# States read in place by the output products, and y, powers and GLU weights in new layouts

## What was changed

The copies into `carry` are gone. The output products take `states` itself as weights, in tiles of 32 rows by 64 columns, eight a group instead of four of 64 by 64. For that `states` is laid out with the chunk innermost, so that the scan's operands step by 64 elements, and the tables hold real and imaginary halves of a channel in the same rows, which lets one transfer save what eight did, in runs of 1 KB instead of 512 bytes. `y` is stored as one row for each chunk, in runs of 4 KB, by two transfers for each 16 channels, and the row of a chunk has the channels in another order, so the rows of `glu_WT` are put into that order in DRAM in the projection. The GLU stage reads `y` in runs of 512 bytes instead of 2 KB.

```diff
+Y_PAD = 1152
@@ project_and_powers
-                    dve.wait_ge(pw_saved[s], 16 * 2 * Q * (b // 2))
+                    dve.wait_ge(pw_saved[s], 16 * (b // 2))
...
-            for q in range(Q):
-                for m in range(2):
-                    rows = slice(rows_of(q, m), rows_of(q, m) + N)
-                    eng.dma_start(powers_d[groups, rows, q // 2].rearrange("g n j -> n g j"),
-                                  table[N * q:N * q + N, :, m]).then_inc(saved, 16)
+            eng.dma_start(powers_d[groups].rearrange("g r m j -> r g (m j)"),
+                          table.rearrange("p g m j -> p g (m j)")).then_inc(saved, 16)
...
+                for h in range(2):
+                    sp.dma_start(glu_w_d.rearrange("(n h r) c -> h n r c", h=2, r=8)[h],
+                                 glu_WT.rearrange("(n r h) c -> h n r c", h=2, r=8)[h]).then_inc(glu_laid, 16)
@@ convolve
-        states = sb("states", [P, XR, CH, 2, BG])
+        states = sb("states", [P, XR, 2, BG, CH])
-        carry = sb("carry", [P, CR, 2, CH, PAIR])
...
-                                last = nc.tensor.matmul(xp[rows, n % 2, at:at + CH], v[:, n % 2, j, q // 2, of:of + N],
+                                last = nc.tensor.matmul(xp[rows, n % 2, at:at + CH], v[:, n % 2, j, m, rows],
...
-                        if j == 0:
-                            pe.wait_ge(carry_ready, n + 1)
-                        for pair in range(2):
-                            for h in range(2):
-                                of = rows_of(pair * 2 + h, 0)
+                        if j == 0 and n % PAIRS == 0:
+                            pe.wait_ge(scan_op, SCAN_OPS * (CH - 2) * (n // PAIRS + 1))
+                        for m in range(2):
+                            for q in range(Q):
+                                pair, h = divmod(q, 2)
+                                rows = slice(N * q, N * q + N)
                                 last = nc.tensor.matmul(yp[CH * h:CH * h + CH, slot, pair, k],
-                                                        carry[of:of + CH, n % CR, pair, :, j],
-                                                        pg_out[of:of + CH, r, pair], start=False, stop=True,
-                                                        skip_group_check=True, tile_position=(of, CH * h))
+                                                        states[rows, n // PAIRS % XR, m, g % BG, :], pg_out[rows, r, m],
+                                                        start=False, stop=(m == 1), skip_group_check=True,
+                                                        tile_position=(N * q, CH * h))
...
-                def spread(n):
...
-                    to = s.y[k * channels:(k + 1) * channels, :].rearrange("(k h) (c p) -> k (h c) p", h=2, p=P)
-                    act.dma_start(to.rearrange("k r p -> r k p"), y_s[:, k % YS].rearrange("r j i p -> r (j i) p")
-                                  ).then_inc(y_saved[k % YS], 16)
+                    to = s.y[:, k * channels * P:(k + 1) * channels * P].rearrange("c (h r) -> h c r", h=2)
+                    for h in range(2):
+                        act.dma_start(to[h], y_s[CH * h:CH * h + CH, k % YS].rearrange("r j i p -> r (j i p)")
+                                      ).then_inc(y_saved[k % YS], 16)
...
-                    nc.vector.tensor_tensor(scan_a[:, :, :], same, S[:, c], ALU.mult).then_inc(scan_op, 1)
+                    nc.vector.tensor_tensor(scan_a[:, :, :], same, S[:, :, :, c], ALU.mult).then_inc(scan_op, 1)
...
@@ glu_and_gate
-                    sp.dma_start(y_t[:, n % YR], s.y[k * P:(k + 1) * P, b * BT:(b + 1) * BT]).then_inc(y_loaded[n % YR], 16)
+                    sp.dma_start(y_t[:, n % YR].rearrange("p (c t) -> p c t", c=TB),
+                                 s.y[b * TB:(b + 1) * TB, k * P * P:(k + 1) * P * P].rearrange("c (p t) -> p c t", t=P)
+                                 ).then_inc(y_loaded[n % YR], 16)
...
+                sp.wait_ge(s.glu_laid, 32)
-                    sp.dma_start(glu_stage[:, k], glu_WT[k * P:(k + 1) * P, :]).then_inc(glu_w_loaded[k], 16)
+                    sp.dma_start(glu_stage[:, k], s.glu_w[k * P:(k + 1) * P, :]).then_inc(glu_w_loaded[k], 16)
@@ s4d_glu_and_gated_ffn
-    s.y = scratch("y_d", (D, L))
+    s.y = scratch("y_d", (CH, D * P + Y_PAD))
+    s.glu_w = scratch("glu_w_d", (D, 2 * D))
```

More of the change, by code:

```diff
@@ L61, in hold @@
     eng.sem_inc(passed, 1)
-def rows_of(q, m):
-    return N * ((q % 2 ^ q // 2) * 2 + m)
 def three_pass(nc, out_, pairs, lhs, rhs, first=True, last=True):
@@ L78, in three_pass, with project_and_powers @@
     return done
-def project_and_powers(nc, s, x_rev, in_WT, in_b, log_dt, C_re, C_im, log_A_real, A_imag, D_skip, u,
+def project_and_powers(nc, s, x_rev, glu_WT, in_WT, in_b, log_dt, C_re, C_im, log_A_real, A_imag, D_skip, u,
                        scan_same, scan_cross, tap_weights, skip):
     ident, minus_half, powers_d = s.ident, s.minus_half, s.powers
+    glu_w_d, glu_laid = s.glu_w, s.glu_laid
     with ExitStack() as ctx:
@@ L231, in pool_powers @@
                 if b >= 1:
-                    pool.wait_ge(pq_saved, 16 * 2 * Q * b)
+                    pool.wait_ge(pq_saved, 16 * b)
                     hold(pool, pool_passed)
@@ L509, in _ @@
                     for m, sign in enumerate((1.0, -1.0)):
-                        to = rows_of(q, m)
-                        ins = nc.vector.tensor_scalar(tap_weights[to:to + N, q // 2, :, q], root_b[N * q:N * q + N, m],
+                        ins = nc.vector.tensor_scalar(tap_weights[N * q:N * q + N, m, :, q], root_b[N * q:N * q + N, m],
                                                       sign, None, ALU.mult)
@@ L625, in _ @@
                 for i in range(2):
-                    sp.wait_ge(pw_saved[i], 16 * 2 * Q * ROUNDS // 2)
+                    sp.wait_ge(pw_saved[i], 16 * ROUNDS // 2)
             @block.gpsimd
@@ L674, in _ @@
                     pool_powers(pool, n // 8, n % 8 // 2)
-                pool.wait_ge(pq_saved, 16 * 2 * Q * POOL_ROUNDS)
+                pool.wait_ge(pq_saved, 16 * POOL_ROUNDS)
         nc.clear_and_free_semaphores(semaphores)
@@ L690, in convolve @@
         sb, ps, sem = tensors(nc, s, ctx)
-        XR, IR, OR, TR, PAIR, CR, YR, YS = 2, 8, 5, 3, 2, 2, 2, 2
+        XR, IR, OR, TR, PAIR, YR, YS = 2, 8, 5, 3, 2, 2, 2
         PAIRS = BG // PAIR
-        states = sb("states", [P, XR, CH, 2, BG])
+        states = sb("states", [P, XR, 2, BG, CH])
         pg_in = sb("pg_in", [P, IR, 2, P])
@@ L714, in convolve @@
         taps_loaded = [sem(f"taps_loaded{i}") for i in range(TR)]
-        taps_cleared, cleared, carry_ready = sem("taps_cleared"), sem("cleared"), sem("carry_ready")
+        taps_cleared, cleared = sem("taps_cleared"), sem("cleared")
         v_turned, v_ready, x_ready, x_kept = (sem(n) for n in ("v_turned", "v_ready", "x_ready", "x_kept"))
@@ L815, in take_in @@
                                 rows = slice(N * q, N * q + N)
-                                of = rows_of(q, m)
-                                last = nc.tensor.matmul(xp[rows, n % 2, at:at + CH], v[:, n % 2, j, q // 2, of:of + N],
+                                last = nc.tensor.matmul(xp[rows, n % 2, at:at + CH], v[:, n % 2, j, m, rows],
                                                         u[:, (n * PAIR + j) * Q + q, :],
@@ L902, in keep_x @@
                     if b >= XR:
-                        act.wait_ge(carry_ready, n - XR * PAIRS + 1)
+                        act.wait_ge(out_used, (n - XR * PAIRS + 1) * PAIR)
                     if turns_taps(n):
@@ L907, in keep_x @@
                         last = nc.scalar.activation(
-                            states[:, b % XR, 1:CH, m, g:g + PAIR],
-                            xp[:, n % 2, 0:PAIR * 2 * CH].rearrange("p (j m c) -> p m c j", j=PAIR, m=2)[:, m, 0:CH - 1],
+                            states[:, b % XR, m, g:g + PAIR, 1:CH],
+                            xp[:, n % 2, 0:PAIR * 2 * CH].rearrange("p (j m c) -> p m j c", j=PAIR, m=2)[:, m, :, 0:CH - 1],
                             ACT.Copy, scale=(1.0, -1.0)[m])
@@ L961, in keep_y @@
                     if k >= YS:
-                        act.wait_ge(y_saved[k % YS], 16 * (k // YS))
+                        act.wait_ge(y_saved[k % YS], 32 * (k // YS))
                     elif k == 0:
@@ L979, in _ @@
                 for b_in, b_out in PHASES:
-                    if b_out is not None:
-                        for i in range(CR):
-                            spread(b_out * PAIRS + i)
                     for i in range(PAIRS):
@@ L987, in _ @@
                                 keep_y(n // 2)
-                            if i + CR < PAIRS:
-                                spread(n + CR)
-                            if n % 2:
                                 save_y(n // 2)
@@ L1004, in _ @@
                 for i in range(YS):
-                    act.wait_ge(y_saved[i], 16 * ((last - i) // YS + 1))
```

(19 more changed lines are left out.)

## What the kernel has to compute

```python
# x: 8192 tokens x 512 channels. S4D: 32 complex states a channel
u = swap(layernorm(x) @ in_W.T + in_b)
K = exp(dtA[:, :, None] * arange(L))          # powers of one step of each state
k = 2 * einsum('hn,hnl->hl', Ceff, K).real    # the kernel of each channel
y = causal_convolution(u, k) + u * D_skip
z = einsum('oh,bhl->bol', glu_W, gelu(y)) + glu_b
a, g = split(z);  out = (a * sigmoid(g)) @ out_W.T + out_b + layernorm(x)
x = x + layernorm(out)
...                                           # then a feed-forward part with mixed experts
```

## Where the time went without the edit

| | us |
|---|---|
| median of 3 runs | 1945.66 (1945.56 to 1984.79) |
| profiled execution, its own time | 1944.52 |
| its span, slowest core (all: 1914.7 to 1942.7) | 1942.7 |
| TensorE busy in the span | 1566.8 (81%) |
| VectorE busy | 1265.6 (65%) |
| ScalarE busy | 851.3 (44%) |
| GpSimd busy | 537.8 (28%) |

### One profiled run, no edit

How to read it: one execution, slowest core, us unless ns; L and a number is a source line. 1 busy time by engine, 2 the same in 40 slices (tenths; PEclk the granted TensorE clock), 3 DMA queues, 4 the chain that set the end, 5 groups by cost and what they waited for, 6 DMA issues and landing times. The chain is left out here.

```text
span 1942.7 us, 29621 instructions; the slowest of 8 cores (1914.7 to 1942.7 us)
## 1 busy us (share of the span) xinstructions
PE 1566.8 (81%) x10181; PEld 1186.0 (61%) x10181; DVE 1265.6 (65%) x3265; ACT 851.3 (44%) x1860; POOL 537.8 (28%) x678
## 2 busy tenths in 40 slices
PE   3998666467777767478999999999999994388797
PEld 3776555354444433266777777777777773276675
DVE  4888999069253440147666776767776663989994
ACT  5997554245656656442333333333333221222222
POOL 1324555300000000004444344444444441122313
PEclk9999888697888777678999999999999997587888
DMA  3223454565878777687433433444443302799991
GB/s 88 76 72 97 121 135 109 144 161 142 212 202 219 209 209 229 200 189 202 130 131 130 130 130 130 136 135 136 140 137 126 123 7 82 252 297 310 306 310 52
DMA packets 209869, 308.31 MB, mean 159 GB/s; under 512 B 24048, under 2 KB 119024, under 8 KB 209720
## 3 DMA queue, kind: packets, MB, share of 16 engines
q1 hardware_dynamic: 155072, 266.65, 45.5%
q10 hardware_dynamic: 53240, 35.59, 6.7%
q0 software_dynamic: 1408, 4.18, 0.9%
HBM read 268.36 MB, written 106.94 MB: 193 GB/s over the span
## 5 line engine op out<-in xcount | busy, mean ns | idle before, releaser
L1450 POOL TENSOR_TENSOR rstdc<-varc,minus_half 128x1 f32<-128x1 f32 x192 | 153.2, 798 | 869.1 <-DVE varc L1314 869.1
L76 PE MATMUL zp<-g_hi,gw_hi 128*128 128x512 f32 x512 | 209.1, 408 | 29.2 <-DVE gw_lo L1413 25.2
L76 PE MATMUL zp<-g_lo,gw_hi 128*128 128x512 f32 x512 | 205.0, 400 | 0.0
L76 PE MATMUL zp<-g_hi,gw_lo 128*128 128x512 f32 x512 | 204.9, 400 | 0.0
L852 PE MATMUL yp<-taps,u 128*64 128x128 f32 x1024 | 147.1, 420 | 35.4 <-DMA taps<-kernel_d 34.1
L1794 DVE SCALAR_TENSOR_TENSOR mixed<-expert,gate,mixed 128x1024 f32<-128x1024 f32 x112 | 164.2, 1466 | 8.0 <-DMA expert<-tw_d 1.1
L953 ACT ACTIVATE carry<-states 32x126 f32<-32x126 f32 x512 | 158.2, 309 | 25.3 <-PE yp L861 13.6
L1017 DVE TENSOR_TENSOR scan_a<-scan_same,states 128x64 f32<-128x64 f32 x248 | 55.8, 225 | 171.8 <-ACT states L907 163.4
L1259 ACT ACTIVATE hp<-hp,gate_bias 128x512 f32<-128x512 f32 x64 | 42.4, 662 | 254.8 <-PE hp L76 254.8
L1235 ACT ACTIVATE work<-zp,half_bias 128x512 f32<-128x512 f32 x64 | 44.0, 688 | 198.0 <-PE zp L76 198.0
L76 PEld LDWEIGHTS zp<-g_hi,gw_hi 128*128 128x128 f32 x512 | 98.4, 192 | 51.1 <-DVE gw_lo L1413 25.4
(11 more groups left out here) (267 smaller groups left out, 4019.6 us busy)
## 6 DMA issues: line engine op xcount, KB each, us to landing
expert<-tw_d SPq DMA_DIRECT2D x128, 512.0 KB, 5.5
taps<-kernel_d SPq DMA_DIRECT2D x64, 512.0 KB
tw_d<-in_TW1T SPq DMA_DIRECT2D x64, 512.0 KB, 5.4
tw_d<-in_TW2T SPq DMA_DIRECT2D x64, 512.0 KB, 6.6
pg_in<-powers_d SPq DMA_DIRECT2D x64, 256.0 KB, 6.2
pg_out<-powers_d SPq DMA_DIRECT2D x128, 128.0 KB, 9.3
y_d<-y_s ACTq DMA_DIRECT2D x32, 512.0 KB, 14.7
y_t<-y_d SPq DMA_DIRECT2D x64, 256.0 KB, 6.5
```

The costliest lines, as they stand in the source:

```text
L76: done = nc.tensor.matmul(out_, a, b, start=(first and k == 0 and m == 0), stop=(last and k == pairs - 1 and m == 2))
L1450: nc.gpsimd.tensor_tensor(rstdc[:, which, i], varc[:, which, i], s.minus_half[:, :], ALU.pow).then_inc(root[which], 1)
```

## Forecast, written ahead of the run

Loads of taps seemed to set the pace with output alone, while TensorE was fullest where input and output mix. The terms 1945.7 - 41 - 8 + 5 + 3 + 2 gave about 1907 us, between 1868 and 1950 us.

## On the chip

The edit hardly moved the run time (+0.49%).

| | before | changed |
|---|---|---|
| median, us | 1946.43 | 1959.57 |
| ratio to before | | 1.0049 (95% interval 1.0028 to 1.0071) |
| profiled execution, its own time | 1944.52 | 1960.91 |
| its span, slowest core | 1942.7 | 1958.7 |

A forecast was written before the change was run, and what follows sets the result against it.

The forecast's parts named there:

- The gain of 41 us: Convolution: TensorE's 24.2 us of waiting for copies vanishes and about half its 34.1 us for taps; together -41 us.
- the end of the projection: Projection's end: two saves replace sixteen that took 17.7 us to issue, so the last powers come earlier; -8 us.
- The longer runs of `y`: Convolution's output: y leaving in 4 KB instead of 512 B pieces returns about half of TensorE's 34.1 us tap wait.
- The scan: Convolution: values 256 bytes apart slow the scan; only the first batch's, about 49 us, is on the path; +3 us.
- The relaid weights: GLU stage: y loads in 512 B pieces under a full TensorE, together with the reordered weights, cost +2 us.
- the four row quarters: Convolution's carry products: quarters side by side keep the old 71.2 us in all; doubled instructions add 5 us.

## Review

### Why the prediction was wrong

The main cause of the outcome: the loads pace the convolution's output, so taking ScalarE's copies away gave back far less there than forecast, while two things that came with their removal cost time, a slower scan (8 us) and `y` stored in another form (7 us). With the scan's operands contiguous again the ratio to before fell from 1.0049 to 1.0009, with `y` stored as before to 1.0011; each of these differences is only just clear of the noise. With the scan, the store, the products and the GLU weights all as before, and the copies still gone, the kernel was 17 us faster than before (0.9912).

**The gain of 41 us (24 from TensorE's waits for the copies, 17 from its waits for taps) did not come; this is the step that failed.** Both were read as idle time that goes when its cause goes, while they were mostly slack under one pace, that of the loads. With half of each load of taps left out, output alone fell from 154.9 to 118.1 us and the phases with input and output side by side from 204.3 to 158.1; TensorE hardly waited for taps any more (2.5 us instead of 38.8) and had become the limit, busy for 19.6 of 20 us. With the copies gone and the scan, the weights, the products and `y` as they were, these two kinds of phase took 349.5 us together against 350.7 before, and TensorE's wait for taps had grown from 34.1 to 47.1 us. That was in the one execution that was traced; in the time the 17 us stand against 32 forecast for the copies and the end of the projection, and some 10 of the 17 are in no trace. So the copies were worth some 14 us at most by these figures (the 10, and 3.8 that the trace shows from the first scan operation to the last carry product), give or take 6 for the noise, and not 24. The prediction had said that the loads of taps seem to set the pace; it should have followed that work taken from ScalarE can then hardly shorten the step, but for the first step of the phase. There the wait for copies was 7.2 us once before (in all, times, longest):

```profile
PE yp L861 <- ACT carry L953: 24.2, 6, 7.2
```

The contiguous scan without copies showed 2.6 us there (first scan operation to first carry product, 51.6 to 49.0).

**The longer runs of `y` were to speed the loads; the new store slowed them.** With `y` back in 512-byte runs and one transfer the ratio fell from 1.0049 to 1.0011, and the cores moved 222.5 instead of 213.5 GB/s with output alone. The two DMA queues before, from 700 to 800 us (packets, MB, share of 16 engines' time), SyncE's with the loads and ScalarE's, mostly with `y`:

```profile
q1 hardware_dynamic: 8686, 16.09, 55.4%
q10 hardware_dynamic: 11244, 5.67, 19.5%
```

Both come to 18.2 GB/s a DMA engine, bytes by the time that it was busy with them: the short runs of `y` were no slower by the byte than the loads. In the new form, from 690 to 790 us, the saves went at 22.3 GB/s an engine and the loads beside them at 17.3, where with the old store they went at 18.3 and 18.4 (medians of the eight cores). The saves gained and the loads, which set the pace, lost. The new form has two parts, runs of 4 KB and two transfers of 64 partitions each, and their shares stay open: with 512-byte runs in two transfers of 64 partitions the kernel was as slow as the changed one (1.0051), but the loads went at 18.3. The Trainium skill, "SBUF — State Buffer", "Door 1: The DMA port swizzle", says that 64 partitions reach half of the 16 ports. The saves of that run agree in kind, with 16.9 GB/s an engine instead of 18.3, but no run here shows the ports themselves.

**The scan was sized at +3 us and measured +9.3.** That only the first batch's scan lies on the path fits the trace, in which TensorE waits for the scan once, for 18.0 us. Its operations went from 225 to 271 ns, 20% and not 6%. The stride alone is worth 11.9 us there (60.9 us against 49.0 with contiguous operands), of which the missing copies gave 2.6 back; in the time it was worth 8 us. The Trainium skill, "SBUF — State Buffer", "Door 1: The DMA port swizzle", says that an access that crosses to a new line of 16 bytes pays a penalty. The trace agrees in kind: with steps of 256 bytes an operation on 64 values a partition took 46 ns more.

**The relaid weights were put at +2 us together with the loads of `y`.** The loads of `y` cost nothing that shows (GLU and gate 690.8 us before, 688.2 after). The copy of the weights delayed the first save of powers from 174.3 to 181.2 us, since its two transfers of 1 MB share the DMA engines with the first inputs; without it the save came at 175.0. In the time that was worth 2 us, within the error.

**The output products were put at the old cost if the four row quarters run side by side, and 5 us more.** They did not double, but they did not stay as they were either: a group's eight products took 0.67 us where the four took 0.45, and all of them 99.1 us of TensorE against 71.2. Little of the 28 us reached the time, since TensorE waits for loads there: with four products of 64 by 64 again the ratio moved by 0.05%, with some 6 us of noise either way, so that the 5 us is neither confirmed nor refuted.

**The end of the projection was nearly right:** 8 us forecast, 6.5 measured (4.6 before the first product of "in" and 1.9 up to the first scan operation), not tried alone. In the two kernels without the copy of the weights, whose first save came at 175 us, about as before, it was 5.0 and 4.2 us.

The sum of the measured terms, by medians of the eight cores, is -6.5 (end of the projection) + 6.9 (later first save) + 9.3 (first scan) + 7.5 (input and output side by side) + 1.0 (output alone) + 0.8 (up to the GLU stage), +19 us, of which 2 come back later; the timed ratio says +9.5 us. The single profiled executions (1960.9 against 1944.5) show the larger figure.

### What to carry to other kernels

When several engines each show some waiting beside a steady stream of loads, do not price their waits one by one: first run the kernel with half of one load left out. If the step shrinks, the loads pace it, and it is bytes that have to go and not work of the engines. A wait named after a copy can turn into a wait named after a load with little change in time. Before work is moved off a busy engine by a new layout, price the layout where it is scanned, stored and prepared; here a stride and a new form of the store cost more than 157 us less work on ScalarE gave back.

### What was unexpected of the hardware

TensorE's granted clock moved with the edits though nothing touched it. With output alone it was 0.82 with eight products of 32 rows (690 to 790 us, busy 72.5 of 100 us) and 0.74 with four of 64 rows (busy 67.4), for the same bytes a step (medians of the cores 0.84 and 0.72); with half of the taps it was busy nearly throughout, and the clock was 1.00:

```profile
700.00:720.00 20.00, 19.62 (x288) 11.24 (x286) 0.00 (x0) 3.26 (x6) 0.00 (x0) 1.00 0.84 227
720.00:740.00 20.00, 19.64 (x290) 11.07 (x286) 0.00 (x0) 3.26 (x6) 0.00 (x0) 1.00 0.77 229
```

So in these stretches the engine that waited for loads also ran slower, and looked busier than it would have at full clock. In the changed kernel's timeline one group's eight products take 0.67 us at a granted clock of 1.00, the upper level of 2.4 GHz, and 1.13 us at 0.50, the lower of 1.2 GHz, after a wait for taps:

```profile
754.92 0.67 PE L858 MATMUL yp<-pg_out,states 32*64 32x128 f32 x16
758.89 1.17 PE L847 MATMUL yp<-taps,u 128*64 128x128 f32 x8 [3.31 <-DMA taps<-kernel_d]
760.00 1.13 PE L858 MATMUL yp<-pg_out,states 32*64 32x128 f32 x16
```

With four products a group, 32 us of work taken from TensorE thus came back in part as a longer wait for taps (3 us) and in part in a lower clock.
